# A graph-attention layer: 32 edge tiles gathered as rows of the input in the first stage and projected inside the edge loop

## The edit

Of 32 groups (6 to 37) the last of the eight tiles is no longer gathered from `htab`. Its rows of the input `x` are gathered in the first stage, into the tile `raw`, by 32 indirect DMAs on GpSimd. The column of source numbers for them is made by a load, a copy on GpSimd, a transpose on TensorE and a copy on VectorE. VectorE takes their mean and variance. In the edge loop ScalarE normalizes one raw tile per group, TensorE transposes it (`turn_raw`), ScalarE evacuates it, TensorE projects it (`project_raw`), and ScalarE writes the 260 columns into the eighth place of `G`. The clearing of `acc` goes from GpSimd to one instruction of ScalarE behind the first stage. The weights of the feed-forward and some small late tiles lie in the space of `raw` and are loaded when the last raw tile has been turned. `make_pair` uses one PSUM bank in place of two, `mix` banks 4 and 6, and `make_pair` begins one group later (`MADE_AT`), with its evacuation in the same group's step of ScalarE.

```diff
+RAW = 32
+RAW_FROM = LISTS + 2
+BATCH = 4
...
-    MADE_AT, MIXED_AT = LISTS - 1, LISTS - 1 + TURNS * LISTS
+    MADE_AT, MIXED_AT = LISTS, LISTS - 1 + TURNS * LISTS
...
-        w1 = sb("w1", [P, KC, FF])
-        w2 = sb("w2", [P, FC, D])
+        late = sb("late", [P, RAW * D])
+        raw = late[:, :].rearrange("p (r n) -> p r n", r=RAW)
+        taken = [0]
+
+        def carve(rows, columns):
+            lo = taken[0]
+            taken[0] += columns
+            assert taken[0] <= RAW * D - GE
+            return late[0:rows, lo:lo + columns]
+
+        w1 = carve(P, KC * FF).rearrange("p (c n) -> p c n", c=KC)
+        w2 = carve(P, FC * D).rearrange("p (c n) -> p c n", c=FC)
...
+        rawT = hst[:, 2, 0:KC * P]
...
+                sp.dma_start(srow, src_in[RAW_FROM * GE:(RAW_FROM + RAW) * GE].rearrange("(g j) -> g j", j=GE)).then_inc(S["src_rows_loaded"], 16)
...
+                sp.dma_start(wout[:, :], wout_in).then_inc(S["wout_loaded"], 16)
+                looped(sp, 1, RAW_LOOPS + 1, step)
+                sp.wait_ge(S["raw_turned"], RAW)
                 for tile, array in loads:
                     sp.dma_start(tile, array).then_inc(S["late_weights_loaded"], 16)
-                looped(sp, 1, LOOPS - 1, step)
+                looped(sp, RAW_LOOPS + 1, LOOPS - 1, step)
...
-            for t in range(NB):
-                gp.wait_ge(S["xn_ready"], t + 1)
-                gp.memset(acc[:, t, :], 0.0).then_inc(S["acc_zeroed"], 1)
-                if t == 2 * BODY - 2:
+            gp.wait_ge(S["src_rows_loaded"], 16)
+            gp.tensor_copy(srow7, srow.rearrange("g (p k) -> g p k", k=TILES)[:, :, TILES - 1]).then_inc(S["src_column_steps"], 1)
+            gp.iota(wide[:, :], [[1, NB * P]], base=0, channel_multiplier=0, allow_small_or_imprecise_dtypes=True).then_inc(S["block_iota_ready"], 1)
+            gp.wait_ge(S["src_column_steps"], 3)
+            for r in range(RAW):
+                if r == CAST_AT:
                     gp.wait_ge(S["dst_loaded"], 48)
                     gp.tensor_copy(du[:, :], dl[:, :]).then_inc(S["table_cast"], 1)
-                if t % BODY == BODY - 1:
-                    lo = (t + 1 - BODY) * P
-                    gp.iota(wide[:, lo:lo + BODY * P], [[1, BODY * P]], base=lo, channel_multiplier=0, allow_small_or_imprecise_dtypes=True).then_inc(S["block_iota_ready"], 1)
+                if r == RAW - GE // D:
+
+                    gp.wait_ge(S["table_steps"], 2)
+                    gp.wait_ge(S["table_cast"], 1)
+                gp.indirect_dma_start(raw[:, r, :], None, x_in, bass.IndirectOffsetOnAxis(ap=src7[:, r:r + 1], axis=0)).then_inc(s_raw[r // BATCH], 16)
...
-            unrolled(step, FIRST)
-            looped(gp, 1, LOOPS - 1, step)
-            unrolled(step, TAIL)
+            unrolled(step, range(RAW_FROM))
+            for g in range(RAW_FROM, 2 * LISTS):
+                step(g, g % LISTS, TILES - 1)
+            looped(gp, 2, RAW_LOOPS, step, TILES - 1)
+            for g in range(RAW_LOOPS * LISTS, RAW_FROM + RAW):
+                step(g, g % LISTS, TILES - 1)
+            unrolled(step, range(RAW_FROM + RAW, NG))
...
+            pe.wait_ge(S["src_column_steps"], 1)
+            pe.transpose(ps[:, 5, 0:RAW], srow7, ident[0:RAW, 0:RAW]).then_inc(S["src_column_steps"], 1)
...
+            def turn_raw(r):
+
+                pe.wait_ge(S["raw_normed"], r + 1)
+                pe.wait_ge(S["raw_rows_ready"], r + 1)
+                for kc in range(KC):
+                    m = pe.transpose(ps[:, 5, kc * P:(kc + 1) * P], raw[:, r, kc * P:(kc + 1) * P], ident[:, :])
+                m.then_inc(S["raw_turned"], 1)
+
+            def project_raw(r):
+
+                pe.wait_ge(S["rawT_ready"], r + 1)
+                for kc in range(KC):
+                    m = pe.matmul(ps[:, 5, 0:ROW], rawT[:, kc * P:(kc + 1) * P], wbig[:, kc, 0:ROW], start=(kc == 0), stop=(kc == KC - 1))
+                m.then_inc(S["raw_projected"], 1)
+
             for g in range(NG):
+                r = g - LISTS
                 sums(g)
+                if 0 <= r < RAW:
+                    turn_raw(r)
                 if g + 1 < NG:
                     turn(g + 1)
                 if g + 2 < NG:
...
                     i, s = divmod(g - MADE_AT, LISTS)
                     for s in BLOCKS[s]:
                         make_pair(i * BODY + s)
+                        if s == BLOCKS[(g - MADE_AT) % LISTS][0] and 0 <= r < RAW:
+                            project_raw(r)
+                elif 0 <= r < RAW:
+                    project_raw(r)
...
+            act.activation(acc[:, :, :].rearrange("p b c -> p (b c)"), eps[:, 0:1].to_broadcast([P, NB * ROW]), ACT.Copy, scale=0.0).then_inc(S["acc_zeroed"], 1)
+            act.wait_ge(S["raw_moments"], RAW)
+            act.activation(rawscale[:, :], mvr[:, :, 1:2].rearrange("p a b -> p (a b)"), ACT.Sqrt, bias=eps[:, 0:1]).then_inc(S["raw_scale_steps"], 1)
...
-            def take_pairs(q):
-
-                for s in BLOCKS[q]:
-                    act.wait_ge(S["pair_made"], made)
-                    act.activation(pair[:, s, :], ps[:, 4 + s % 2, 0:2 * P], ACT.Copy).then_inc(S["pair_taken"], 1)
-                    act.reg_add(made, made, 1)
-
-            def step(g, q, side=None):
+            def take_pair(s):
+
+                act.wait_ge(S["pair_made"], made)
+                act.activation(pair[:, s, :], ps[:, 4, 0:2 * P], ACT.Copy).then_inc(S["pair_taken"], 1)
+                act.reg_add(made, made, 1)
+
+            def norm_raw():
+
+                r = act.snap(kept, min_val=0, max_val=RAW - 1)
+                a = raw[:, bass.ds(r, 1), :].rearrange("p a c -> p (a c)")
+                act.activation(a, a, ACT.Identity, bias=rawshift[:, bass.ds(r, 1)], scale=rawscale[:, bass.ds(r, 1)]).then_inc(S["raw_normed"], 1)
+                act.reg_add(kept, kept, 1)
+
+            def take_rawT():
+
+                act.wait_ge(S["raw_turned"], turned)
+                act.activation(rawT, ps[:, 5, 0:KC * P], ACT.Copy).then_inc(S["rawT_ready"], 1)
+
+            def take_raw_rows(q):
+
+                act.wait_ge(S["raw_projected"], turned)
+                act.wait_ge(S["messages_ready"], n)
+                act.activation(G[:, q % RING, TILES - 1, :], ps[:, 5, 0:ROW], ACT.Copy).then_inc(S["raw_rows_ready"], 1)
+                act.reg_add(turned, turned, 1)
...
+                if "raw" in side:
+                    norm_raw()
...
+                    take_rawT()
+                if "pairs" in side:
+                    take_pair(BLOCKS[q][0])
+                if "raw" in side:
+                    take_raw_rows(q)
+                if "pairs" in side:
+                    for s in BLOCKS[q][1:]:
+                        take_pair(s)
...
-            looped(act, 1, 1 + TURNS, step, take_pairs)
+            looped(act, 1, 1 + TURNS, step, ("pairs", "raw"))
...
-            looped(act, 1 + TURNS, LOOPS - 1, step)
+            looped(act, 1 + TURNS, RAW_LOOPS, step, ("raw",))
+            looped(act, RAW_LOOPS, LOOPS - 1, step, ())
...
+            def raw_statistics(i):
+
+                dve.wait_ge(s_raw[i], 16 * BATCH)
+                if i:
+                    dve.wait_ge(S["raw_moments"], i * BATCH)
+                for j in range(BATCH):
+                    dve.bn_stats(statr[:, j, :], raw[:, i * BATCH + j, :]).then_inc(S["raw_stats"], 1)
+                dve.wait_ge(S["raw_stats"], (i + 1) * BATCH)
+                for j in range(BATCH):
+                    dve.bn_aggr(mvr[:, i * BATCH + j, :], statr[:, j, :]).then_inc(S["raw_moments"], 1)
+
+            for i in range(RAW_EARLY):
+                raw_statistics(i)
...
+                if gathers < TILES:
+                    dve.wait_ge(S["raw_rows_ready"], raws_made)
+                    dve.reg_add(raws_made, raws_made, 1)
...
+            dve.wait_ge(S["raw_scale_steps"], 1)
+            dve.reciprocal(rawscale[:, :], rawscale[:, :]).then_inc(S["raw_scale_steps"], 1)
             mask_dst(0)
+            dve.wait_ge(S["raw_scale_steps"], 2)
+            dve.scalar_tensor_tensor(out=rawshift[:, :], in0=mvr[:, :, 0:1].rearrange("p a b -> p (a b)"), scalar=-1.0, in1=rawscale[:, :], op0=ALU.mult, op1=ALU.mult).then_inc(S["raw_scale_steps"], 1)
...
+            dve.wait_ge(S["block_iota_ready"], 1)
+            dve.wait_ge(S["acc_zeroed"], 1)
             unrolled(step, FIRST)
-            looped(dve, 1, 1 + TURNS, step)
+            looped(dve, 1, 1 + TURNS, raw_step)
             take_context()
-            looped(dve, 1 + TURNS, LOOPS - 1, step, add_mix)
+            looped(dve, 1 + TURNS, RAW_LOOPS, raw_step, add_mix)
+            dve.wait_ge(S["raw_rows_ready"], RAW + 1)
+            looped(dve, RAW_LOOPS, LOOPS - 1, step, add_mix)
```

More of the change, by code:

```diff
@@ L71, in gps_layer @@
     assert EREST % TILES == 0 and D == HF == 256 and NB % BODY == 0 and QK == P
+    RAW_LOOPS = 1 + RAW // LISTS
+    assert RAW % LISTS == 0 and RAW % BATCH == 0 and 1 + TURNS <= RAW_LOOPS < LOOPS - 1
```

(140 more changed lines are left out.)

1 line of the change is left out of this document (removed).

## The computation

```python
xn = layernorm(x)
# graph attention
h = einsum('ni,hio->hno', xn, W)                  # 4 heads x 64
e = (h @ a_src)[:, src] + (h @ a_dst)[:, dst]
e = where(e >= 0, e, 0.2 * e) * edge_weight
p = exp(e - max(e))
alpha = p / (segment_sum(p, dst)[:, dst] + 1e-10)
gnn = segment_sum(h[:, src] * alpha[..., None], dst)
# linear attention: softmax of the keys over the nodes
q, k, v = split(xn @ W_qkv)
mix = (q * scale) @ (softmax(k, nodes)^T v) @ W_out + b_out
x = x + gnn + mix
# feed-forward of the tokens with the largest router weights
xn2 = layernorm(x); w = xn2 @ wr + br; sel = the KK largest w
y = (gelu(xn2 @ w1 + b1) @ w2 + b2) * w           # of sel, 0 elsewhere
out = x + y + xn2
```

## Baseline

| | |
|---|---|
| median of 3 runs | 764.61 us (762.7 to 765.14) |
| span of the profiled execution | 765.7 us |
| PE, PEld busy | 630.2 us (82%), 516.4 us (67%) |
| DVE, ACT busy | 528.1 us (69%), 187.0 us (24%) |
| POOL busy | 440.8 us (58%) |
| chain that ended last | PE 35%, POOL 32%, issue 20%, DMA 5%, DVE 4% |

### One profiled run, no edit

How to read it: one execution, slowest core, us unless ns; L and a number is a source line. 1 busy time by engine, 2 the same in 40 slices (tenths; PEclk the granted TensorE clock), 3 DMA queues, 4 the chain that set the end, 5 groups by cost and what they waited for, 6 DMA issues and landing times.

```text
span 765.7 us, 13024 instructions
## 1 busy us (share of the span) xinstructions
PE 630.2 (82%) x3369; PEld 516.4 (67%) x3370; DVE 528.1 (69%) x1318; ACT 187.0 (24%) x652; POOL 440.8 (58%) x507
## 2 busy tenths in 40 slices
PE   6995566778776777888898888887689999999997
PEld 5753445666665565556666666666578999999986
DVE  6835556566665566575757677676769993999995
ACT  3614101111111211210211112212225444333331
POOL 2537777776777777667767777677701007433320
PEclk9997888887888889688878888887879999999999
DMA  8394544555445545444544445454400002010010
GB/s 240 108 259 131 135 133 135 137 137 135 122 136 127 134 131 138 110 125 124 136 122 125 128 133 134 120 134 130 110 15 1 2 1 87 29 35 29 28 36 17
DMA packets 61118, 81.34 MB, mean 106 GB/s; under 512 B 30606, under 2 KB 41757, under 8 KB 60927
## 3 DMA queue, kind: packets, MB, share of 16 engines
q0 software_dynamic: 18816, 52.21, 25.2%
q1 hardware_dynamic: 41055, 27.51, 13.5%
q10 hardware_dynamic: 1184, 0.79, 0.4%
HBM read 73.83 MB, written 6.64 MB: 105 GB/s over the span
## 4 chain that ended last, share of the span: by engine, by line
PE 35%; POOL 32%; issue 20%; DMA 5%; DVE 4%; DVEq 1%; ACT 1%; SPq 0%; POOLq 0%; ACTq 0%
POOL G L414 32%; PE ps L651 12%; PE ps L669 11%; PE ps L533 4%; DMA G<-htab,srcr 2%; PE ps L455 2%; PE ps L612 2%; DVE msg L1023 1%; DMA htab<-hst 1%; PE ps L610 1%; DMA x<-in_x 1%; PE ps L675 1%; PE ps L641 1%; DVEq L254 1%; DMA srcr<-in_src 1%
## 5 line engine op out<-in xcount | busy, mean ns | idle before, releaser
L414 POOL DMA_INDIRECT G<-htab,srcr x392 | 374.6, 956 | 144.0 <-issue 134.0
L533 PE MATMUL ps<-msg,oh 128*128 128x260 f32 x784 | 227.5, 454 | 21.8 <-DVE msg L1023 19.5
L533 PEld LDWEIGHTS ps<-msg,oh 128*128 128x128 f32 x784 | 180.4, 234 | 61.7 <-issue 25.9
L1023 DVE TENSOR_TENSOR msg<-G,ps 128x1024 f32<-128x1024 f32 x98 | 115.2, 1217 | 23.8 <-ACT ps L781 22.4
L780 ACT ACTIVATE msg<-et,negR 128x32 f32<-128x32 f32 x49 | 15.8, 322 | 367.9 <-DVE rj L1018 367.3
L651 PEld LDWEIGHTS ps<-xnT,w 128*128 128x128 f32 x800 | 93.0, 192 | 3.3 <-ACT xnT L825 2.1
L651 PE MATMUL ps<-xnT,w 128*128 128x128 f32 x800 | 93.7, 275 | 1.4 <-ACT xnT L825 1.4
L669 PE MATMUL ps<-w,wide 128*128 128x256 f32 x400 | 90.9, 380 | 0.0
L669 PEld LDWEIGHTS ps<-w,wide 128*128 128x128 f32 x400 | 74.0, 190 | 10.4 <-issue 1.3
L838 ACT ACTIVATE wide<-ps,b 128x128 f32<-128x128 f32 x200 | 57.1, 373 | 81.9 <-PE ps L651 81.9
L509 PE MATMUL ps<-ad,ohT 128*128 x584 | 44.1, 206 | 25.7 <-DVE ohT L992 13.5
(11 more groups left out here) (176 smaller groups left out, 708.2 us busy)
## 6 DMA issues: line engine op xcount, KB each, us to landing
dstb<-dstu_d SPq DMA_DIRECT2D x49, 256.0 KB
G<-htab,srcr POOLq DMA_INDIRECT x392
htab<-hst SPq DMA_DIRECT2D x25, 130.0 KB, 3.0
out<-G SPq DMA_DIRECT2D x24, 128.0 KB, 1.7
w<-in_L_ffn_w SPq DMA_DIRECT2D x4, 512.0 KB
kT<-w_d SPq DMA_DIRECT2D x1, 1600.0 KB, 6.3
x<-in_x SPq DMA_DIRECT2D x2, 640.0 KB, 9.8
x<-in_x SPq DMA_DIRECT2D x2, 512.0 KB, 6.9
```

Of the source, the lines that this page charges most:

```text
L414: gp.indirect_dma_start(G[:, q % RING, k, :], None, htab, bass.IndirectOffsetOnAxis(ap=srcr[:, q, k:k + 1], axis=0)).then_inc(s_g[q % RING ...
L533: m = pe.matmul(sums_of(p), oh[:, p, k, :], msg[:, k, :], start=(k == 0), stop=(k == TILES - 1))
L1023: dve.tensor_tensor(msg[:, tiles, 0:HF].rearrange("p k (h o) -> p k h o", h=HEADS), G[:, q % RING, tiles, 0:HF].rearrange("p k (h o) -> p ...
```

## A guess before measuring

GpSimd's row gathers paced most of the old edge loop; the change was expected to close a serial chain through ScalarE, TensorE and VectorE. 764.6 + 30 + 0 + 4 gave about 798 us; predicted 797 us, range 766 to 820.

## On the chip

The edit cost 8.8% of the run time.

The changed kernel takes 833.88 us (median of 4 runs, 824.47 to 835.95) against 764.79 us before in the same comparison: ratio 1.0881, 95% interval 1.0842 to 1.092. It is 69 us slower. The profiled executions span 834.1 us and 765.7 us.

What follows compares the result with a forecast made beforehand.

Steps and rivals of the forecast that it cites:

- this chain: Edge loop: exponentials wait for ScalarE's raw-row write, behind TensorE's expansion and first pair; 10.5 us at full clock.
- 30 us for the 20 steps with pairs: Edge loop, 20 groups with pairs: some 11.7 us each for 10.15, plus 30 us.
- 4 us for the first stage: First stage: 32 gathers of 1.27 us move the first table gather from 48 to about 52 us, plus 4.
- the term of the 12 steps: 12 groups with mix: TensorE busy 8.5 us of each 10.1, 1.4 us more work, so they gain nothing: 0.
- the first part of the chain through VectorE: Edge loop: 4.5 us from messages to the end of the logits' first reduce, then 1.8 us to the one-hot's end.
- The step before the change: Edge loop, groups with pairs in the kernel before: taken as 10.15 us each.
- The clock: Edge loop, steps with pairs: a clock of 0.8 adds some 0.5 us to the chain.
- The expected gain: Edge loop: one gather in eight less could give 8.9 us per group, about 40 us in 32 groups; nearly none expected.
- The other way out that the prediction named: Edge loop: busier TensorE gets a higher clock, chain closes within 9.3 us, about 30 us gained, 738 us; faster 0.18.

Runs made afterwards that it cites:

- the pairs' coupling alone: Kernel before, with only the pairs made one group later, in one PSUM bank, and taken by ScalarE in the same step, ahead of the next exponentials: 784.1 us.

## Looking back

### Why the prediction was right in its direction and too small in size

**The main cause.** The change makes 32 of the 49 steps of the edge loop serial: ScalarE copies the projected raw rows and, in 20 of them, the pair of a step ahead of the exponentials of the next group, so these wait until TensorE has done sums, transposes, expansion, pair and projection. With the same work and the two copies moved behind the exponentials, one step later, the kernel took 764.34 us in place of 833.88, the time of the kernel before (ratio 0.9998). Below, this kernel is the one with the chain opened. The prediction named this chain as what would make the kernel slower, and that holds.

**Where the forecast fell short.** It had 30 us for the 20 steps with pairs, nothing for the 12 steps behind them, 4 us for the first stage and nothing for the rest. The traces have 41.7, 16.5, 7.9 and 2.3 us. So the step that failed most is the term of the 12 steps, put at nothing, and next to it the length of the chain in the 20. The rest is the last 12 steps of the loop, 2.5 us longer; they were 2.8 us longer when only matmuls were added to earlier steps, and the cause stays open.

**The length of the chain was mis-sized.** The prediction led the first part of the chain through VectorE: 4.5 us from the messages to the logits and 1.8 us to the next one-hot, with all that follows 11.7 us for a step. The trace of the changed kernel shows 12.6 us (251.9 us for 20 steps). TensorE takes the sums of the group first, in program order, and only then the expansion. In the step at 212 us the sums take 6.48 us; with the half of the messages before them (1.2 us) and the raw transposes and the turn behind them (0.4 us) that is over 8 us before the expansion can start. The prediction never had the sums on the path. Its branch through VectorE, 6.3 us in its sum, was longer than that as well: in the same step the first one-hot ends 8.2 us after the start of the messages (211.08 to 219.30), 2.2 us of it idle in front of that one-hot. In 14 of the 20 steps TensorE's branch ends last and the expansion follows the turn at once; in the other 6 TensorE waits 0.4 to 0.9 us for the one-hot. The step before the change was read too short on the other side: 10.15 us from one step, where the 20 steps took 10.5 on average. By luck that hid 7 us of the 18 us by which the 20 new steps were longer than forecast.

**The clock was put in as a small extra, and it lies on that branch.** The prediction gave it 0.5 us a step. The granted clock of the 20 steps is 0.82, as before the change, but it is uneven, and the low stretches fall on the sums: in the 20 steps with pairs their 320 matmuls take 110.3 us, against 89.3 before and 78.9 with the chain opened. That is 5.5, 4.5 and 3.9 us a step. Windows of TensorE in the changed kernel: length, busy time, clock, DMA share, GB/s.

```profile
206.70:212.50 5.80, 2.56 (x19) 0.89 0.46 126
212.50:219.10 6.60, 6.54 (x19) 0.58 0.30 80
...
431.00:434.60 3.60, 1.46 (x6) 1.00 0.66 157
434.60:438.40 3.80, 3.73 (x18) 1.00 0.19 48
```

Behind 5.8 us in which it was busy for 2.56, TensorE ran the next sums for the most part at 1.2 GHz and took 6.48 us; in a stretch granted 1.00 (2.4 GHz) the same 16 matmuls take 3.74 us. Over the kernel the sums' matmuls total 247.1 us against 227.5 before and 216.0 with the chain opened, where the 20 steps were granted 0.90. So the closed chain has slower sums on it, by 1 us a step against the kernel before. The Trainium skill, "TensorE: Matmul & The Clock Gate", section "What's actually happening", says that the default state is throttled and activity releases it. The stretch at 206.70 us and the totals agree. The stretch at 431.00 us, idle for more than half of its length and with the clock at 1.00 in it and behind it, shows that not every idle stretch is followed by a low clock.

**The later 12 steps were expected to gain and lose nothing; they lost 16.5 us.** The prediction charged them only with TensorE's load and left out that the same wait stands there: ScalarE copies raw rows ahead of the exponentials in them too. With the copies behind the exponentials they took 135.6 us in place of 142.9, so 7.3 us are the order's. The other 9.2 us over the kernel before (126.4) stay even then. They are not the matmuls' alone, since these cost 2.8 us there when added to the kernel before. One thing that the trace with the chain opened shows is TensorE's order: the projection and the mix of a step are issued ahead of the next sums, and the messages of the step at 379.44 us were ready at 381.8 while the sums began only at 387.49, behind both. How the 6.4 us divide between this and the ring of gathers was not tried.

**The first stage was charged 4 us for the later gathers and cost 7.9 us at the first step with raw work, 9.1 us at the first exponentials.** The gathers part was right: the first table gather starts at 52.82 in place of 48.30 us. But it does not end the stage. VectorE makes the statistics of four raw tiles between two reads of the keys out of PSUM, about 1.8 us each time, and the table load and the exponentials of ScalarE stand behind the last of them:

```profile
65.21 1.40 DVE L1065 BATCH_NORM_STATS2 statr<-late 128x6 f32<-128x256 f32 x4
66.64 0.38 DVE L1068 BATCH_NORM_AGGREGATE mvr<-statr 128x2 f32<-128x6 f32 x4
...
67.05 0.32 ACT L795 ACTIVATE rawscale<-mvr,eps 128x32 f32<-128x32 f32 x1 [13.98 <-DVE mvr L1068]
...
68.06 1.28 ACT L802 ACT_TABLE_LOAD   x1
```

The first exponentials of the edge loop start at 73.36 us; before, the same table load stood at 58.90 and they started at 64.21. This share is read from the traces; no run had this stage alone.

**The expected gain.** Seven gathers in place of eight do save time once nothing else closes the loop: with the chain opened the 20 steps with pairs take 9.6 us for 10.5, 17.3 us in all. The first stage gives back 8.2 us, the 12 steps behind 9.2 and the last 12 steps 2.8. In the profiled executions that leaves 2.8 us more than before; in the medians (764.34 and 764.42 us) it leaves nothing. The other way out that the prediction named, a busier TensorE with a higher clock that lets the gathers set the pace, is what the kernel with the chain opened shows in these 20 steps (clock 0.90 in place of 0.82); it needs the chain to be open.

**Pairs and raw rows each close the chain.** With the pairs' coupling alone on the kernel before it took 784.1 us, 19 us more in the 20 steps with pairs and hardly anything elsewhere. In the 12 steps behind the pairs, where only the raw rows stand ahead of the exponentials, VectorE waits 34.3 us for exponentials in the changed kernel and 5.6 us in the kernel before. With TensorE's new matmuls alone, waited for by nobody, it took 772.08 us. The added matmuls do not explain 69 us, and the added gathers and statistics, which the kernel with the copies moved keeps in full at 764.34 us, do not either; the place of the copies does.

The Trainium skill, "PSUM — Partial Sum Buffer", section "Engine vs sequencer instructions", states that the queues of ScalarE, VectorE and GpSimd are strict FIFO. The traces agree: in the changed kernel the exponentials never overtake the copy that waits, though the running maximum that they use was read out 2.4 to 4.6 us before in 19 of the 20 steps with pairs, and 8.1 us in one.

### What to carry to other kernels

When an evacuation (a copy of a result out of PSUM) is put into a loop, look at what stands behind it in the same engine's queue: if that feeds the critical engine, take the result one step later, behind it. ScalarE was busy for 28% of the time here and still set the pace. An engine's load says what a piece of work costs when nobody waits for it (7.7 us here); the order says what it costs when somebody does (the whole change cost 69 us, and moving the copies took all of it back).

When the chain of a step is added up, follow every engine's own program order, and take the longest branch at each join, with durations at the clock that the waits will leave.

### What the runs showed of the hardware that was not expected

The same 16 sums matmuls took 3.74 us in one step and 6.48 us in another of the same kernel, by the granted clock of the stretch alone (1.00 and 0.58). With the copies behind the exponentials the 20 steps with pairs were granted 0.90 in place of 0.82 with the same matmuls, so the shorter waits came with faster matmuls.

Clearing all 6500 columns of `acc` in one ScalarE instruction took 5.62 us, against 25 memsets of GpSimd of about 0.32 us each, some 8 us, before the change.
